# Weight chunks two a batch, loaded by SyncE, and the feed-forward's first rows prepared beside the attention's last steps

**Trace summary.** One profiled execution on the slowest core, in us unless ns is written; L12 is line 12 of the kernel. 1 busy time (PEld: TensorE's weight loads), 2 busy tenths in 40 slices (PEclk: granted clock), 3 DMA queues, 4 the chain that ended last, 5 costly groups with the idle time before them and its releaser, 6 DMA issues.

```text
span 1265.2 us, 28891 instructions
## 1 busy us (share of the span) xinstructions
PE 1157.3 (91%) x10276; PEld 830.8 (66%) x10276; DVE 987.4 (78%) x2065; ACT 953.2 (75%) x2418; POOL 743.4 (59%) x518
## 2 busy tenths in 40 slices
PE   5588789999999899998999999999999759999998
PEld 3256567777777677776777777777776525555554
DVE  6877658888888888888778898888886358888885
ACT  2438777778878888888888787778877438888886
POOL 2487556778676776767677787768773022222221
PEclk9789889999999999999999999999999679999999
DMA  6133421111122212221121111111110011212110
GB/s 222 37 100 114 133 93 41 33 33 26 49 56 56 56 47 69 56 60 48 47 61 39 34 25 42 46 32 25 30 23 19 2 55 51 67 52 66 50 59 34
DMA packets 81437, 69.12 MB, mean 55 GB/s; under 512 B 48280, under 2 KB 62616, under 8 KB 81304
## 3 DMA queue, kind: packets, MB, share of 16 engines
q1 hardware_dynamic: 71608, 49.02, 14.1%
q10 hardware_dynamic: 9696, 18.36, 5.0%
HBM read 51.09 MB, written 16.25 MB: 53 GB/s over the span
## 4 chain that ended last, share of the span: by engine, by line
PE 58%; ACT 21%; issue 7%; DVE 7%; POOL 4%; ACTq 1%; DMA 1%; DVEq 0%; SPq 0%; POOLq 0%
PE PJ L640 25%; PE PT L777 8%; ACT Pb L1143 7%; PE Z L958 5%; PE Z L767 4%; ACT PTs L1157 4%; PE CTX L792 4%; PE PJ L982 3%; POOL kr L502 2%; PE CTX L810 2%; PE PJ L724 1%; ACTq L1035 1%; ACT KF L1125 1%; PE PT L971 1%; ACT W L1053 1%
## 5 line engine op out<-in xcount | busy, mean ns | idle before, releaser
L502 POOL TENSOR_TENSOR kr<-kvar,half 128x16 f32<-128x16 f32 (+1 forms) x96 | 317.3, 3305 | 76.5 <-DVE kvar L1488 69.0
L1143 ACT ACTIVATE Pb<-Z,nmax 100x345 f32<-100x345 f32 x512 | 277.7, 556 | 17.3 <-DVE SD L1516 14.1
L1521 DVE TENSOR_REDUCE nmax<-Z 100x2 f32<-100x690 f32 x256 | 220.6, 868 | 44.2 <-PE Z L767 44.2
L1157 ACT ACTIVATE PTs<-PT 128x400 f32<-128x400 f32 (+1 forms) x384 | 192.7, 502 | 65.1 <-PE PT L777 61.7
L777 PE MATMUL PT<-ident,Pb 100*128 100x100 f32 (+1 forms) x1536 | 208.7, 259 | 31.9 <-ACT PTs L1157 30.1
L777 PEld LDWEIGHTS PT<-ident,Pb 100*128 100x128 f32 (+1 forms) x1536 | 165.7, 149 | 88.2 <-issue 53.0
L958 PE MATMUL Z<-W,XQT 128*128 128x512 fp8e4 (+1 forms) x600 | 128.7, 365 | 2.0 <-issue 1.2
L1143 ACT ACTIVATION_READ_ACCUMULATOR Pb<-Z,nmax 100x1 f32 x512 | 109.4, 214 | 0.0
L502 POOL TENSOR_TENSOR qr<-qvar,half 125x16 f32<-125x16 f32 x26 | 77.0, 2963 | 41.5 <-DVE qvar L1470 41.4
L958 PEld LDWEIGHTS Z<-W,XQT 128*128 128x128 bf16 x600 | 58.8, 98 | 60.9 <-issue 5.3
L499 POOL TENSOR_TENSOR KT1low<-KF,KT1high 128x512 fp32r<-128x512 f32 (+1 forms) x48 | 58.3, 1215 | 64.3 <-DVE KT1high L1503 64.3
(11 more groups left out here) (218 smaller groups left out, 3044.2 us busy)
## 6 DMA issues: line engine op xcount, KB each, us to landing
Yf<-yT SPq DMA_DIRECT2D x32, 361.0 KB, 3.5
XC<-x_scratch SPq DMA_DIRECT2D x25, 256.0 KB, 2.7
out<-OUT SPq DMA_DIRECT2D x25, 256.0 KB, 2.0
Xb<-x SPq DMA_DIRECT2D x25, 250.0 KB
x_scratch<-X SPq DMA_DIRECT2D x25, 250.0 KB
VB<-vd_scratch SPq DMA_DIRECT2D x256, 4.0 KB, 1.9
RW<-w1r ACTq DMA_DIRECT2D x4, 704.0 KB, 4.7
RW<-w2r ACTq DMA_DIRECT2D x4, 704.0 KB, 4.1
```

The source lines that it names most:

```text
L502: pool.tensor_tensor(dst, src, half[0:rows, 0:n], ALU.pow).then_inc(ready, 1)
L1143: act.activation(Pb[0:S1, g % 2, j, :], S[j][0:S1, 0:MAIN], ACT.Exp, bias=nmax[:, h:h + 1], accum_out=rsum[b[1] % 2][:, h:h + 1]).then_inc ...
L1157: act.activation(PTs[CH * (g % 2) + c][0:ROWS[c], :], PT[0:ROWS[c], 0:GROUP * S1], ACT.Copy).then_inc(pt_copied, 1)
L1521: dve.tensor_reduce(nmax[:, h:h + 2], Z[0:S1, 2 * i:2 * i + 2, 0:MAIN], X, ALU.max, negate=True).then_inc(s_max, 1)
```

**Timings so far.**

| | before |
|---|---|
| median of 3 runs | 1264.77 us |
| profiled execution, its own time | 1267.11 us |
| span of the profile | 1265.2 us |
| granted TensorE clock, mean | 0.968 |
| TensorE matmuls busy | 1157.3 us, 91% |
| VectorE busy | 987.4 us, 78% |
| ScalarE busy | 953.2 us, 75% |
| GpSimd busy | 743.4 us, 59% |
| rounding of a chunk (ScalarE, line 1047) | 48 x 589 ns, starts 325.6 to 675.5 us |
| ternary copy of a chunk (ScalarE, line 1053) | 48 x 513 ns, starts 332.2 to 685.4 us |

**Task.**

```python
def attention(x, y, ...):                  # x: layer-normalised rows
    q = ln_head(x @ Wq + bq); k = ln_head(y_main @ Wk + bk); v = y_main @ Wv + bv
    k_dca = ln_head(y_dca @ Wkd + bkd); v_dca = y_dca @ Wvd + bvd
    ctx = softmax(q k^T * SCALE) v + softmax(q k_dca^T * SCALE) v_dca
    return ctx @ Wo + bo
def bitlinear(x, w):
    xn = rmsnorm(x)                        # int8-like rounding per row
    s = 127 / max|xn|;        xq = clip(round(xn * s), -128, 127) / s
    t = 1 / mean|w|;          wq = clip(round(w * t), -1, 1) / t
    return xq @ wq.T
x = x + attention(layernorm(x), ctx, ...)
h = layernorm(x)
x = x + bitlinear(silu(bitlinear(h, w1)) * bitlinear(h, w2), w3)
```

**Change tried.** The chunks go two a batch beside batches 5 to 28: a chunk is rounded in one quarter of the softmax and made ternary in the next, so a quarter has one of the two. SyncE loads them a step ahead; each of the two buffers holds two chunks in turn. In the join, SyncE loads six tiles of rows before step 31. The early buffers are put in another order in SBUF, which makes room for these. The first two tiles are normalised and quantised within steps 31 and 32. TensorE turns tile 0 into a bank of the scores, and does its first up piece inside step 32 and the other two, with tile 1's transposes, between steps 32 and 33, before the last two output projections. The other engines do the first tile's body there or behind step 34.

```diff
...
+AHEAD = 6
...
         def steps(eng, body):
 
-            for k in range(BATCH + 3):
+            for k in range(BATCH + 1):
                 body((0, k))
 
+        def last_steps(body):
+
+            for k in range(BATCH + 1, BATCH + 3):
+                body((0, k))
+
         def tsteps(eng, body):
 
-            body((0, 0), True, True, False)
...
-        TERNARY = {8 + k: range(NG * k, NG * k + NG) for k in range(CHUNKS // NG)}
+        TERNARY = {5 + k: (None, 2 * k, None, 2 * k + 1) for k in range(CHUNKS // 2)}
 
         def rounded_in_front(b, g):
 
-            if g:
-                return [pieces(TERNARY, b)[g - 1]] if pieces(TERNARY, b) else []
-            return [pieces(TERNARY, shift(b, -1))[NG - 1]] if pieces(TERNARY, shift(b, -1)) else []
+            at_ = pieces(TERNARY, b if g else shift(b, -1))
+            return [at_[g - 1]] if at_ and at_[g - 1] is not None else []
+
+        def chunk_place(q):
+            k = q // 2 % 2 * CHUNK
+            return RW[q % 2][:, k:k + CHUNK]
...
+            def load_chunks(b):
+
+                for q in pieces(TERNARY, b)[1::2]:
+                    n, c = divmod(q, CHUNKS // 3)
+                    sp.wait_ge(f_abs, 12)
+                    sp.wait_ge(f_loaded[q % 2], 16 * (6 + q // 2))
+                    need(sp, f_quant, q - 3)
+                    sp.dma_start(chunk_place(q), raw[n][:, c * CHUNK:c * CHUNK + CHUNK]).then_inc(f_loaded[q % 2], 16)
...
+                load_chunks(next1)
...
-            for k in range(4):
+            for k in range(BATCH - 1):
+                body((0, k))
+
+            sp.wait_ge(v_done, CH * BATCH)
+            sp.wait_ge(kt_low, CH * BATCH)
+            sp.wait_ge(qt_low, TILES)
+            for p in range(2):
+                sp.wait_ge(x1_stored[p], 16 * 4)
+            for k in range(AHEAD):
                 load_t((0, k))
+            for k in range(BATCH - 1, BATCH + 3):
+                body((0, k))
+            for p in range(2):
+                sp.wait_ge(x1_stored[p], 16 * TILES // 2)
 
             def tbody(t, loads, prepares, projects):
                 if projects:
                     store_t(shift(t, -1))
-                if loads:
...
+            steps(pool, body)
             t_rsqrt((0, 0))
             roots((0, 0))
             back((0, 0))
             t_rsqrt((0, 1))
             roots((0, 1))
-
-            def tbody(t, loads, prepares, projects):
-                back(shift(t, 1))
-                if prepares:
-                    t_rsqrt(shift(t, 2))
-                roots(shift(t, 2))
-
+            last_steps(body)
+            tbody((0, 0), True, True, False)
...
+                    if at(b, 32):
+                        turn_t((0, 0))
...
+                    if at(b, 32):
+                        pe.wait_ge(f_quant, CHUNKS)
+                        ups((0, 0), 0)
...
+            def turned_bank(t):
+
+                return (S[2], PT)[t[1]] if isinstance(t[0], int) and t[1] < 2 else PJ[0]
+
 
             def turn_t(t):
                 pe.wait_ge(t_quant, tnum(t) + 1)
-                if isinstance(t[0], int) and t[1] == 0:
-                    pe.wait_ge(x1_ready, TILES)
+                if at(t, 0):
+                    pe.wait_ge(p_exp, H * BATCH)
+                    pe.wait_ge(s_dca, NG * BATCH)
                 else:
                     pe.wait_ge(t_ready, tnum(t))
+                if at(t, 1):
+                    pe.wait_ge(pt_copied, CH * NG * BATCH)
+                if at(t, 2):
+                    pe.wait_ge(x1_ready, TILES)
+                    pe.wait_ge(ctx_copied, BATCH)
                 for c in range(QC):
-                    mm = pe.transpose(XTB[:, c * P:c * P + P], TZ[:, c * P:c * P + P], ident[:, :])
+                    mm = pe.transpose(turned_bank(t)[:, c * P:c * P + P], TZ[:, c * P:c * P + P], ident[:, :])
                 mm.then_inc(t_turned, 1)
...
-            pe.wait_ge(ctx_copied, BATCH)
-            pe.wait_ge(f_quant, CHUNKS)
-            turn_t((0, 0))
...
+            steps(pe, body)
+            ups((0, 0), 1)
+            turn_t((0, 1))
+            ups((0, 0), 2)
+            last_steps(body)
...
             def load_piece(m):
 
-                n, c = divmod(m, 4) if m < 12 else divmod(m - 12, CHUNKS // 3)
-                w = HID if m < 12 else CHUNK
-                act.dma_start(RW[m % 2][:, 0:w], raw[n][:, c * w:c * w + w]).then_inc(f_loaded[m % 2], 16)
+                n, c = divmod(m, 4)
+                act.dma_start(RW[m % 2][:, :], raw[n][:, c * HID:c * HID + HID]).then_inc(f_loaded[m % 2], 16)
 
             def sum_piece(m):
                 act.wait_ge(f_loaded[m % 2], 16 * (m // 2 + 1))
                 act.activation(RW[m % 2][:, :], RW[m % 2][:, :], ACT.Abs, accum_out=wabs[:, m:m + 1]).then_inc(f_abs, 1)
                 act.wait_ge(f_abs, m + 1)
-                load_piece(m + 2)
+                if m + 2 < 12:
+                    load_piece(m + 2)
 
             def round_piece(q):
                 m = 12 + q
                 act.wait_ge(f_loaded[m % 2], 16 * (m // 2 + 1))
                 act.wait_ge(f_step, 1)
-                act.activation(RW[m % 2][:, 0:CHUNK], RW[m % 2][:, 0:CHUNK], ACT.Copy, bias=MAGIC,
+                act.activation(chunk_place(q), chunk_place(q), ACT.Copy, bias=MAGIC,
                                scale=wscale[:, q * 3 // CHUNKS:q * 3 // CHUNKS + 1]).then_inc(f_rounded, 1)
 
             def ternary_piece(q):
                 n, c = divmod(q, CHUNKS // 3)
                 act.wait_ge(f_clipped, q + 1)
-                act.activation(ternary[n][:, c * CHUNK:c * CHUNK + CHUNK], RW[q % 2][:, 0:CHUNK], ACT.Copy, bias=-MAGIC,
+                act.activation(ternary[n][:, c * CHUNK:c * CHUNK + CHUNK], chunk_place(q), ACT.Copy, bias=-MAGIC,
                                saturate=False).then_inc(f_quant, 1)
-                if q + 2 < CHUNKS:
-                    act.wait_ge(f_quant, q + 1)
-                    load_piece(12 + q + 2)
 
             def high_w(w, full, s, value, done):
                 act.wait_ge(s, value)
...
+                    if at(b, 33):
+                        square_t((0, 0))
...
+                    if at(b, 33):
+                        copy_t((0, 0))
...
-            square_t((0, 0))
-            copy_t((0, 0))
-            square_t((0, 1))
...
+            steps(act, body)
+            last_steps(body)
+            square_t((0, 1))
+            tbody((0, 0), True, True, False)
             tsteps(act, tbody)
...
+                    if at(b, 32):
+                        means((0, 0))
...
+                    if at(b, 32):
+                        dve.wait_ge(t_largest, 1)
+                        factors((0, 0))
+                        t_quantise((0, 0))
...
+                    if at(b, 32):
+                        t_stats((0, 1))
+                        dve.wait_ge(t_bn, 2)
+                        t_moments((0, 1))
+                        t_norm((0, 1))
+                        t_max((0, 1))
+                        means((0, 1))
...
+                    if at(b, 31):
+                        t_stats((0, 0))
+                        dve.wait_ge(t_bn, 1)
+                        t_moments((0, 0))
...
+                    if at(b, 31):
+                        t_norm((0, 0))
+                        t_max((0, 0))
...
-            dve.wait_ge(ctx_copied, BATCH)
-            for k in range(2):
-                t_stats((0, k))
-                dve.wait_ge(t_bn, k + 1)
-                t_moments((0, k))
-                t_norm((0, k))
-                t_max((0, k))
-                means((0, k))
-                if k == 0:
-                    dve.wait_ge(t_largest, 1)
-                    factors((0, 0))
-                    t_quantise((0, 0))
...
+            steps(dve, body)
+            tbody((0, 0), True, True, False)
+            last_steps(body)
             tsteps(dve, tbody)
...
```

More of the change, by code:

```diff
@@ L103, in build @@
         Wq = pair("Wq", [P, QC, QD], early)
-        Wo = pair("Wo", [P, QC, QD], early)
         Wk = pair("Wk", [P, KC, QD], early)
         Wv = pair("Wv", [P, KC, QD], early)
-        Bq, Bk, Bo = (sb(n, [P, QD], F32, early) for n in ("Bq", "Bk", "Bo"))
-        Xb = [sb(f"Xb{i}", [QR, QD], F32, early) for i in range(4)]
+        Bq, Bk = (sb(n, [P, QD], F32, early) for n in ("Bq", "Bk"))
         Yf = sb("Yf", [P, KC * S2], F32, early)
         Y = [pair(f"Y{i}", [P, KC * S2], early) for i in range(2)]
+        XNT = pair("XNT", [P, QC * QR], early)
+        Qb = sb("Qb", [QR, QD], F32, early)
+        QF = sb("QF", [P, QD], F32, early)
+        Kb = [sb(f"Kb{i}", [P, QD], F32, early) for i in range(CH)]
+        Ksq = sb("Ksq", [P, QD], F32, early)
+        KF = [sb(f"KF{i}", [P, NG, P], F32, early) for i in range(2)]
+        Wo = pair("Wo", [P, QC, QD], early)
+        Bo = sb("Bo", [P, QD], F32, early)
+        Xb = [sb(f"Xb{i}", [QR, QD], F32, early) for i in range(4)]
         xstat = sb("xstat", [QR, 6], F32, early)
@@ L114, in build @@
```

(45 more changed lines are left out.)

**Effect.** The kernel now needs 3.5% less time.

The changed kernel takes 1222.09 us (median of 4 runs, 1221.55 to 1223.36) against 1265.92 us for the kernel before (4 runs, 1264.15 to 1270.06); the ratio is 0.9651, 95% interval 0.9625 to 0.9677.

The account below looks back on a forecast made before the run. The prediction took TensorE to be held up by waits on ScalarE in the batches with chunks and by idle time in the join: 1264.8 - 20 - 13 = 1231.8 us, predicted as 1232, 8 in 10 between 1222 and 1247.

Parts of the forecast that it names:

- A wait for the chunk's own load, 0.47 us each.: ScalarE's stops in batches 8 to 19: 21.8 us over 46 waits for the chunk's load, which the change takes away.
- 20 us forecast: Batches with chunks: 20 us of TensorE's 25 us excess idle time counted as gained.
- the 25 us: Batches 8 to 19: TensorE's excess idle time, nearly all in two waits on ScalarE of 15.1 and 9.5 us.
- The term for what is given back: Batches with chunks, twice as many after the change: 5 us given back as small waits.
- 13 us forecast: Join: gain of 21 - 8 = 13 us from loading and normalising rows beside the last steps.
- The 21 us: Join: time between output projection and second tile's up projections, all taken to be on the end's path.
- the cost of the first tile's work: Join: the first tile's 24 matmuls and transposes ahead of the output projection cost about 8 us, delays included.
- The way to the other side: TensorE waits about 1 us at each disturbed stop however short; 24 batches lose 49 us, giving 1276 us; slower 0.05.

**Why the gain was larger than forecast, and which steps failed.**

**The main cause.** TensorE lost time at two places in every batch with chunks: ahead of the transposes of the probabilities, in the third quarter of the softmax, and ahead of turning the cross part, in the first. At each it waited for a ScalarE instruction that stood behind a chunk's work. The change made ScalarE's delay there short: from 1.48 to 0.39 us. The batches gained 26.3 of the 45.5 us of span. What a batch lost grows with this one length:

| kernel | ScalarE's delay at the two places | loss of a batch |
|---|---|---|
| before (four chunks a batch) | 1.48 us | 2.84 us |
| two a batch, loads behind the copies | 0.96 and 0.99 us | 1.43 us |
| four a batch, loads by SyncE | 0.87 us | 1.33 us |
| changed kernel | 0.39 us | 0.28 us |
| copies moved away from there | none | 0.10 us |

(The loss is a fifth of five batches' time less the 135.66 us of five plain ones. The delay is from the ternary copy's start to that of the attention's next instruction. All but the first kernel have the new join.) The chunks' work that stood in the other two quarters of the softmax was nearly free: with copies and roundings both there, 0.87 us a stop, the kernel took 1214.88 us, less than the changed kernel's 1222.09. How much chunk work a batch has explains it less well: four stops of 0.87 us, one in each quarter, lost less than two of 0.96 to 0.99 us at the two places with 0.5 us in the other quarters, though they are more work. What 0.87 us at these two places alone would cost was not measured.

**Which part of the chunk change gained it.** Taking the loads out from behind ScalarE's copies did more than the spread. Measured up to the same copy of the context, late in the batches (937.16 us before, 910.89 after, so 26.3 us): with loads ahead by SyncE and four chunks a batch it came at 919.51, 17.6 us earlier; with the spread, and the loads left behind ScalarE's copies, at 937.40, no earlier at all. As whole kernels, both with the new join, they took 1230.03 and 1247.76 us, and the join alone 1248.3. The spread gains only once the loads are away, another 8.6 us. But it need not be SyncE that issues: with ScalarE issuing behind the roundings, a batch ahead, the kernel took 1224.42 us. That run moved the issue and also had its wait met long before, so it leaves open which of the two made it cheap.

**"A wait for the chunk's own load, 0.47 us each."** The prediction put ScalarE's 0.47 us of idle time ahead of each rounding down to this. The reading was wrong, and the list of waits named the copy ahead, not a load, as what ended them. The data had long arrived: the load in the gap belongs to a later chunk, and the chunk's own had been issued a quarter earlier (at 370.52 us for a rounding at 376.95), while such a load took a median 2.3 us to land. The load in the gap had to wait for the end of the copy ahead, since it reuses a buffer, and it was in ScalarE's own queue, so the attention's next instruction stood behind the emptying of ScalarE and the issue of 0.33 us. Spreading alone would have cured a wait for data, since each load then has a batch to arrive; the gap stayed, and so did the loss. The Trainium skill, DMA: Bandwidth & Descriptors, section "Anatomy of one DMA — SWDGE (gpsimd) path", says that any semaphore wait of a DMA happens on the issuing sequencer before it is dispatched. That section is on GpSimd's path; on ScalarE's queue the trace of the kernel with two chunks a batch and the loads behind the copies agrees, with the next instruction 0.99 us behind the start of the copy instead of 0.39. The Trainium skill, DMA: Bandwidth & Descriptors, section "Issuing engines are not separate DMA queues", says that issuing from several engines only saves the sequencer's time, usually small against the DMA. The traces agree: the issue of 0.33 us is small against the 2.3 us that a load took to land, and moving it to SyncE made no load land sooner (a median 4.8 us in the changed kernel, 2.4 to 3.4 with four chunks a batch). What the issue and the wait ahead of it held up was not small: 17.6 us of TensorE's time.

**The size of the batches' gain: 20 us forecast, 26.3 measured.** The step that failed is the 25 us that the prediction put down as the whole loss of the batches with chunks, taken from TensorE's busy time and its waits. The time from batch to batch says 12 x 2.84 = 34 us: five batches took 149.84 us with chunks and 135.66 without. The busy column hides the rest: the same 1401 matmuls count 134.93 us busy in five plain batches and 137.77 us in five with four chunks, so 0.57 us of each batch's loss is called busy. The Trainium skill, Perfetto Trace Analysis, says in its opening lines, on how close a kernel is to its roofline, that matmul busy time is a bad metric because matmuls are pipelined; here too it misleads, by the difference of 137.77 and 134.93 us for the same matmuls. The term for what is given back was near: 5 us forecast, 24 x 0.28 = 6.6 us measured.

**The size of the join's gain: 13 us forecast, 17.6 measured.** The prediction took the 21 us between the end of the output projection and the feed-forward's second tile as gained, less a cost for the first tile's work done earlier. The 21 us are indeed gone, the projection running into that tile's matmuls without a gap. The step that failed is the cost of the first tile's work moved ahead of the projection, put at 8 us. It cost 47.46 - 43.94 = 3.5 us, where 47.46 us is the time after from an early projection to the second tile, and 43.94 us is the time before from the same early projection to the end of the last one (971.54 to 1015.48). Part of the work stands where TensorE had waited 2.4 us for the context's low part. And TensorE ran the same instructions in less time: it was busy 43.36 us over the whole join before and 39.13 after, so that 4.2 of the 17.6 us are busy time and 13.3 idle time. The last projections took 7.2 us before: most of their first seven matmuls took 0.63 us each, at a granted clock of 0.50 (1.2 GHz), and TensorE had stood idle for 2.45 us just ahead. They took 5.8 us after, at 0.39 us each from the second on at a granted clock of 1.00 (2.4 GHz), straight behind the first tile's matmuls. That the earlier work kept the clock up is not shown by itself, as no run changed it alone. With the new join alone, and the chunks as before, the kernel took 1248.3 us against 1267.31, 19 us less, which confirms its share.

**The way to the other side.** The rival was that TensorE waits about as much at a disturbed stop however short it is. It is false: 1.48 us of delay lost 2.84 us a batch, 0.39 us lost 0.28. It came near to the truth in one form: with the chunks spread out and the loads kept behind the copies, twice as many batches with half the loss each gained nothing.

**What to carry to other kernels.**

Side work in a busy engine's queue costs by its place: find the instruction another engine waits for, and keep side work away from the stretch ahead of it, before you make the side work shorter or spread it. A DMA issue whose wait is for the engine's own last instruction drains that engine; issue it from an idle queue, or where what it waits for has long happened. Take a loss from the distance between the same marks in disturbed and undisturbed repetitions, not from busy time.

**What the runs showed of the hardware that I had not expected.**

- A load issued by ScalarE cost its compute nothing where its wait had been met long before: it was issued at 400.93 us, inside the activation that began at 400.83, and the next one began 0.54 us behind that one, as in the changed kernel without such a load (399.54 and 400.08). Five batches took 137.20 us with these loads and 137.04 without. Behind a wait for the activation just ahead, it held the next one back by 0.6 us (0.99 against 0.39).
- TensorE's busy time in the profile, in which the ends of matmuls are modelled, grew for identical work when it was held up: 134.93 us for 1401 matmuls in 135.66 us, 137.77 us for as many in 149.84 us, both at a granted clock of 1.00.
